# Bias additions, row statistics and mask transposes of a routed layer, placed anew

### What is the reference?

```python
def _L0_ffn_ref(hidden_states, W, b, A, B, gate_w, gate_b):
    RANKS = (8, 16, 32, 64)
    out = jnp.einsum('bsd,od->bso', hidden_states, W) + b
    x = hidden_states.reshape(-1, d_in)
    scores = x @ gate_w.T + gate_b
    probs = jax.nn.softmax(scores, axis=-1)
    routing_weights, selected = jax.lax.top_k(probs, TOPK)      # TOPK = 1
    ...                                                          # so the weight is 1
    lora_outputs = jnp.stack([x @ A[:r, :].T @ B[:, :r].T for r in RANKS], axis=1)
    sel = jnp.take_along_axis(lora_outputs, selected[:, :, None], axis=1)
    ...
    return out + final.reshape(bsz, seq, -1)

x = _layernorm(x + _L0_attn_ref(x, ...), axis=-1)
x = _layernorm(x + _L0_ffn_ref(x, ...), axis=-1)
x = _layernorm(x + _L1_attn_ref(x, ...), axis=-1)
x = _layernorm(x + _L1_ffn_ref(x, ...), axis=-1)
```

### Which lines change?

Three things are placed anew. The statistics of tiles 4 to 7 go from the end of the attention stage into the routed stage, behind the remainders of the first four turned tiles; the root, the inverse and the normalisation of those tiles follow later as well. TensorE runs the first base product before it turns tiles 4 to 7, turns back the second low-rank product and then the first masks, and turns the second masks behind the fifth base product instead of ahead of the first `lora`. The eight bias additions leave GpSimd and are VectorE's, two behind the normalisation, two behind the first `route`, four behind the fourth final sum. ScalarE's order follows: its copies of the query and key weights lie earlier, and the first final normalisation stands ahead of the upper part of the second masks.

```diff
                     dve.wait_ge(op, 8 * PAIRS - 8 + j + 1)
                     dve.tensor_tensor(keep.x[:, j, :], tail_bank(j), keep.x[:, j, :], ALU.add).then_inc(tail_read, 1)
-                    dve.wait_ge(tail_read, j + 1)
-                    keep.n1.stats(dve, j, keep.x[:, j, :])
+                    if j < 4:
+                        dve.wait_ge(tail_read, j + 1)
+                        keep.n1.stats(dve, j, keep.x[:, j, :])
...
# TensorE
                 down_rank(0)
-                turn_x1(4)
-                turn_x1(5)
                 base(0)
                 back(0)
-                turn_x1(6)
-                turn_x1(7)
+                for j in range(4, ST):
+                    turn_x1(j)
                 base(1)
                 down_rank(1)
                 base(2)
+                back(1)
                 turn_lo(0)
-                back(1)
                 base(3)
-                turn_lo(1)
                 for j in range(4):
                     lora(j)
                 for j in range(4, ST):
                     base(j)
+                    if j == 4:
+                        turn_lo(1)
                     lora(j)
...
# ScalarE
                 upper_x(0, 0)
-                n1.root(act, 4, ST, 1)
                 upper_x(1, 1)
...
                 w_copy(3)
+                act.copy(b_hh[:], bT2).then_inc(w_h, 1)
+                n1.root(act, 4, ST, 1)
+                qkv_copy(0, range(2))
                 act.wait_ge(n1.inv_ok, 4)
...
-                act.copy(b_hh[:], bT2).then_inc(w_h, 1)
                 ag_copy(0)
+                qkv_copy(0, range(2, DK))
                 for j in range(4, ST):
                     upper_x(j, j)
-                qkv_copy(0, range(DK))
-                qkv_copy(1, range(2))
+                qkv_copy(1, range(DK))
                 ag_copy(1)
                 upper_lo(0)
-                qkv_copy(1, range(2, DK))
+                n2.root(act, 0, 1, 0)
+                n2.root(act, 1, 2, 1)
+                normalise(0)
                 upper_lo(1)
-                n2.root(act, 0, 1, 0)
-                for j in range(1, 4):
+                for j in range(2, 4):
                     n2.root(act, j, j + 1, j)
                     normalise(j - 1)
...
# VectorE
+                def add_bias(j):
+                    dve.wait_ge(tr_ps, j + 1)
+                    dve.tensor_tensor(keep.x[:, j, :], keep.x[:, j, :], bias, ALU.add).then_inc(biased, 1)
...
+                for j in range(4):
+                    lower_x(j, j)
+                for j in range(4, ST):
+                    n1.stats(dve, j, keep.x[:, j, :])
                 n1.variance(dve, 4, ST)
-                lower_x(0, 0)
                 n1.inverse(dve, 4, ST, 1)
                 dve.wait_ge(n1.inv_ok, 3)
-                lower_x(1, 1)
                 n1.normalise(dve, 4, keep.x[:, 4, :])
-                lower_x(2, 2)
                 n1.normalise(dve, 5, keep.x[:, 5, :])
-                for j in range(3, ST):
+                dve.wait_ge(keep.small_in, 16)
+                for j in range(2):
+                    add_bias(j)
+                for j in range(4, ST):
                     lower_x(j, j)
-                dve.wait_ge(keep.small_in, 16)
                 route(0)
+                for j in range(2, 4):
+                    add_bias(j)
                 lower_lo(0)
                 route(1)
+                add(0)
+                add(1)
+                n2.inverse(dve, 0, 1, 0)
                 lower_lo(1)
-                add(0)
-                for j in range(1, 4):
+                for j in range(2, 4):
                     add(j)
                     n2.inverse(dve, j - 1, j, j - 1)
                 n2.inverse(dve, 3, 4, 3)
+                for j in range(4, ST):
+                    add_bias(j)
...
# GpSimd
                 pool.tensor_tensor(b_ll[:], bT2, b_hh[:].bitcast(F32), ALU.subtract).then_inc(w_l, 1)
-                for j in range(ST):
-                    pool.wait_ge(tr_ps, j + 1)
-                    pool.tensor_tensor(keep.x[:, j, :], keep.x[:, j, :], bias, ALU.add).then_inc(biased, 1)
```

### What did one profiled run look like?

One profiled execution on the slowest core, in us unless ns is written; L12 is line 12 of the kernel. 1 busy time (PEld: TensorE's weight loads), 2 busy tenths in 40 slices (PEclk: granted clock), 3 DMA queues, 4 the chain that ended last, 5 costly groups with the idle time before them and its releaser, 6 DMA issues. The chain is left out here.

```text
span 1547.3 us, 23953 instructions
## 1 busy us (share of the span) xinstructions
PE 1451.9 (94%) x8301; PEld 1021.0 (66%) x8301; DVE 905.1 (58%) x1361; ACT 807.5 (52%) x1731; POOL 533.6 (34%) x495
## 2 busy tenths in 40 slices
PE   5799999999999999999978987999999999999996
PEld 4566776766776776677646864555555548888885
DVE  4345554545554455555567637766666417877877
ACT  3555665555665655566443422556556565433433
POOL 0234444333444333444034134313131013444442
PEclk9799999999999999999989998999999999999999
DMA  5255445344445435434510045443435114000000
GB/s 184 67 44 39 48 50 45 39 49 38 40 47 52 35 47 43 37 47 41 86 55 1 1 55 69 57 55 51 59 45 100 46 43 189 1 1 0 1 28 28
DMA packets 46785, 75.90 MB, mean 49 GB/s; under 512 B 17664, under 2 KB 23296, under 8 KB 45824
## 3 DMA queue, kind: packets, MB, share of 16 engines
q1 hardware_dynamic: 42368, 64.54, 29.2%
q0 software_dynamic: 4352, 10.49, 5.0%
HBM read 42.49 MB, written 2.10 MB: 29 GB/s over the span
## 5 line engine op out<-in xcount | busy, mean ns | idle before, releaser
L737 DVE TENSOR_REDUCE nmax<-sc 128x1 f32<-128x128 f32 (+7 forms) x256 | 192.6, 753 | 150.8 <-PE sc L482 150.8
L1610 ACT ACTIVATE l_probs<-l_banks 128x512 f32<-128x512 f32 (+3 forms) x384 | 171.8, 493 | 134.9 <-PE l_banks L1554 84.3
L1650 DVE TENSOR_REDUCE pm<-l_sm 128x2 f32<-128x1024 f32 (+1 forms) x192 | 179.2, 957 | 102.1 <-PE l_sm L1529 63.8
L665 ACT COPY pt<-tb 128x512 f32<-128x512 f32 (+3 forms) x256 | 129.3, 505 | 198.5 <-PE tb L496 195.4
L657 ACT ACTIVATE probs<-sc,nmax 128x128 f32<-128x128 f32 (+7 forms) x256 | 190.6, 745 | 54.7 <-DVE nmax L737 54.5
L496 PE MATMUL tb<-ident,probs 128*128 128x128 f32 x1152 | 174.1, 276 | 2.8 <-DVE pt L745 1.2
L78 PE MATMUL sc<-k_h,q_h 128*128 128x512 f32 (+4 forms) x384 | 144.8, 377 | 14.4 <-DVE q_l L761 8.4
L1551 PE MATMUL l_banks<-qk_bufs 128*128 128x512 f32 (+3 forms) x384 | 143.9, 417 | 6.7 <-DMA qk_bufs<-mT 3.8
L78 PE MATMUL sc<-k_l,q_h 128*128 128x512 f32 (+4 forms) x384 | 132.0, 344 | 0.0
L78 PE MATMUL sc<-k_h,q_l 128*128 128x512 f32 (+4 forms) x384 | 131.9, 344 | 0.0
L520 PE MATMUL mb<-pt,ckv 128*64 128x512 f32 (+2 forms) x736 | 131.7, 493 | 0.0
(11 more groups left out here) (282 smaller groups left out, 3109.4 us busy)
## 6 DMA issues: line engine op xcount, KB each, us to landing
gated_late<-in_gated SPq DMA_DIRECT2D x11, 768.0 KB, 14.2
wout<-in_w_out SPq DMA_DIRECT2D x16, 512.0 KB, 7.2
late<-late SPq DMA_DIRECT2D x128, 64.0 KB, 2.0
rb<-rT SPq DMA_DIRECT2D x62, 128.0 KB, 8.8
qk_bufs<-late SPq DMA_DIRECT2D x96, 64.0 KB, 6.1
qk_bufs<-late POOLq DMA_DIRECT2D x96, 64.0 KB, 6.6
nope_t<-in_nope_by_dim SPq DMA_DIRECT2D x16, 192.0 KB, 5.6
late<-in_gated SPq DMA_DIRECT2D x3, 768.0 KB, 9.2
```

The costliest lines, as they stand in the source:

```text
L665: act.copy(pt[i // 4][:, e, j0:j0 + nb, (i % 4) * P:(i % 4 + 1) * P], tb[TB[g]][:, 0:nb, :]).then_inc(pt_act, 1)
L737: dve.tensor_reduce(nmax[:, n % 4:n % 4 + 1], row, axes, ALU.max, negate=True).then_inc(negmax, 1)
L1610: act.activation(probs[(NC * g + c) % RING][:, h, 0:w], banks[:, (E_STEPS * g + n) % SLOTS, 0:w], ACT.Exp).then_inc(exped, 1)
L1650: dve.tensor_reduce(pm[g % 2][:, :, s, i, half], slot(("m", g, n))[:, :, 0:w], AX.X, ALU.max, negate=True).then_inc(freed, 1)
```

### How fast was the old version?

| | before |
|---|---|
| median of 3 runs, us | 1548.15 (1544.55 to 1549.65) |
| profiled execution, us | 1549.18 |
| its span, us | 1547.3 |
| mean granted TensorE clock | 0.975 |
| PE busy | 1451.9 us (94%) |
| DVE busy | 905.1 us (58%) |
| ACT busy | 807.5 us (52%) |
| POOL busy | 533.6 us (34%) |

### Faster or slower?

The kernel needs nearly the same time, 0.34% less.

The change made the kernel faster: 1542.79 us median of 7 runs (1540.74 to 1545.53) against 1548.18 us (1544.55 to 1550.22), a ratio of 0.9966 with a 95% interval from 0.9955 to 0.9977. That is 5.4 us by the medians, and 3.6 to 7.0 us by the interval.

The account below looks back on a forecast made before the run. TensorE, held up by other engines at the handover, sets the pace from the first projection. Terms 3.4 + 4.1 + 2.3 + 1 - 3.5 gave 7 to 8 us gained, so 1540.5 us, range 1536 to 1546 us.

Parts of the forecast that it names:

- The handover: From latent attention to routed linear layer: TensorE's 4.5 us wait loses four tiles' statistics on VectorE, gaining 3.4 us.
- The long comparison: Routed stage, masks: a tiny VectorE comparison took 8.94 us, read as locked out by GpSimd, causing TensorE's 4.1 us wait.
- The slow clock behind the wait: Base product after the mask wait: it took 5.20 us against 2.88 us; 2.3 us should go with the wait.
- The 4.1 + 2.3 us: Routed stage on TensorE: 4.1 us of mask wait and 2.3 us of slow base product behind it should go.
- GpSimd is rid of the bias additions: Routed stage: without 10.06 us of additions GpSimd finishes query and key remainders sooner, in pieces; the 4.1 us wait should go.
- The mask turns behind one more product: Routed stage on TensorE: mask transposes stand behind one more product, helping remove the 4.1 us wait; no separate size.
- What VectorE gives back: After the first final sum: four bias additions, 2.8 us, and a mask remainder, 0.69 us, cost 3.5 us.
- some 10 us: Routed stage on TensorE: the fifth base product should start some 10 us earlier.
- the sum: Up to the first projection: 3.4 + 4.1 + 2.3 + 1 - 3.5 gives a gain of 7 to 8 us.
- a way to lose: Second mask turn, behind ScalarE's normalisation, stalls TensorE 3 us; with 9 us of such stalls the kernel ends at 1550.
- The feared wait of the additions for GpSimd: VectorE's bias additions and statistics, only in SBUF, wait for GpSimd; part of the 9 us of stalls ending at 1550.
- The gain reaches the end: Behind the first projection: TensorE sets the pace, so the 7 to 8 us gain should reach the kernel's end.

### Why was the prediction right, and where a step of it was not?

The main cause of the outcome is two waits of TensorE that went: the one at the handover between the stages fell from 4.5 to 1.1 us, and the one for the first masks from 4.1 us to none. The time from the start of the last attention products to the first projection fell by 6.9 us, from 64.80 to 57.89 us, and the kernel by 5.4 us, from 1548.18 to 1542.79 us. Of the 6.9 us, 3.9 us hang on the new place of the four statistics, and the rest of the change without it brought 3.0 us.

1. **The handover, forecast at 3.4 us: right.** TensorE's first turn of a tile came 3.4 us sooner (7.5 to 4.1 us from the start of the last attention products), its wait falling from 4.5 to 1.1 us. With only the statistics put back at the end of the attention stage, and all else of the change kept, the first projection came 3.9 us later and the kernel took 1546.43 us. So the statistics cost nothing in their new place, where TensorE has a low-rank product and a base product to run. With this part alone on the kernel before, the time was 1543.23 us and the first projection came 5.4 us sooner, more than the 3.4 us of the handover, because the wait for the first masks went as well. The new order of TensorE has its share: without it, TensorE waited 2.5 us for the tiles whose statistics had moved, and its second base product came only 1.1 us sooner.

2. **The long comparison holds TensorE up: right.** The masks hang on a comparison of 16 numbers a partition that took 8.94 us in the kernel before, and 8.88 us in a second trace of it. With nothing changed but a pause of GpSimd behind its bias additions it took 0.20 us, and the first projection came 4.4 us sooner (60.40 us against 64.80 us; the kernel 1545.37 us). The slow clock behind the wait belonged to it: the base product there took 5.20 us, at a mean granted clock of 0.54 over 828.8 to 834.0 us, and 3.01 us after the change. The 4.1 + 2.3 us forecast for this are in the traces; the pause alone brought 4.4 us of them, since the second masks were then waited for 2.9 us.

   The Trainium skill says on the page "SBUF — State Buffer", in "Who interferes with whom", that a VectorE instruction with both inputs in SBUF contends with a GpSimd instruction that reads SBUF, and that the one that issues first has the shared ports for its whole instruction. The traces agree where two multiplications of the masks, 0.37 us together when GpSimd rests, took 2.45 us beside it. By that rule alone the comparison would have waited for one GpSimd instruction at most, 1.26 us; it took 8.94 us, so the measurement decides.

3. **That it goes because GpSimd is rid of the bias additions: wrong.** This is the step that failed. With the eight additions put back on GpSimd and the rest of the change kept, GpSimd worked 20.6 us without a gap, and the comparison took 0.69 us; TensorE waited for no mask, and the first projection came 0.3 us later than with the change (1541.66 us for the kernel). With only the four statistics moved on the kernel before, the additions still on GpSimd, the comparison took 0.41 us. Nor is the earlier handover needed: with only the statistics put back and the rest of the change kept, the comparison took 0.88 us. So the earlier handover alone is enough, and so is the rest of the change without it. Moving the additions to VectorE gained nothing beside the rest; what it does alone on the kernel before was not measured. Why the comparison is long in the one order of work and short in the others stays open.

4. **The mask turns behind one more product: right in direction, small.** With their old places and the rest of the change the first projection came 0.85 us later (1544.34 us).

5. **What VectorE gives back, forecast at 3.5 us: right in kind, 4.3 us in size.** The fifth base product came 11.2 us sooner, where some 10 us were forecast; the first projection only 6.9 us sooner. VectorE's final sums, the additions of the products to the tiles, show where it went: the first came 11.5 us sooner than before, the third 9.3 us, the fifth 6.9 us. Between the first and the third stands the remainder of the second masks, 0.69 us as forecast, with 1.35 us of idle time ahead of it that the sum had at nothing. VectorE waited there for ScalarE's copy of these masks, which ScalarE makes only behind its normalisation of the first final tile (0.81 us). The prediction had named this order as a way to lose, at a stall of TensorE of 3 us; TensorE waited 1.6 us. With the masks turned earlier VectorE's idle time was the same 1.35 us, so it comes from ScalarE's order. Between the third sum and the fifth stand four bias additions, 2.49 us where 2.8 us were forecast; without them the first projection came 2.2 us sooner (1538.68 us). The feared wait of the additions for GpSimd is in the trace too: the first two took 3.46 us beside GpSimd's subtractions, at 806.25 us, where two others took 1.35 us. With the longer waits for tiles the clock fell again (0.67 as the mean granted clock over 833.8 to 838.2 us), and the sixth base product took 4.31 us instead of 2.98 us.

6. **The gain reaches the end: right as far as can be seen.** It was still 6.9 us at the start of the next stage. The medians show 5.4 us, with 3.6 to 7.0 us by the interval, where 7.7 us were forecast (1540.5 us; 1542.79 us measured). The stretch behind it, equal in all kernels tried, differs by up to 2.7 us between single executions. Nothing in the traces gives the gain back there, and I can't say more of the missing 1.5 us.

The sum forecast 7 to 8 us by the first projection, and 6.9 us were measured. That is in part luck: the largest part of it, the wait for the masks with the slow product behind it, went for a reason that the prediction didn't have (point 3).

### What carries over to other kernels?

Before a block whose engines start together, look at what the last engine still does that the next block doesn't need at once. Four statistics there cost 3.9 us, and nothing behind the next block's first products. Give the engine that waited something else to run first: where TensorE kept its old order, 2.5 us of waiting came back inside the block.

A tiny VectorE instruction that lasts many times its usual time beside a busy GpSimd is worth a test of its own: make GpSimd pause, and see what TensorE gains. Don't move work between the two engines for it until that is known; here the move bought nothing beside the rest of the change, and four of the moved additions cost 2.2 us where VectorE had become the pace.

### What did the runs show of the hardware that was not expected?

A VectorE instruction with both inputs in SBUF can be passed over by GpSimd again and again. In the kernel before the comparison began at 816.97 us, during the seventh bias addition, and ended at 825.91 us, just behind GpSimd's last instruction of that stretch, at 825.87 us. Seven further GpSimd instructions of 1.26 us went ahead of it; a second trace of that kernel repeats it, with 8.88 us. GpSimd in the kernel before, behind the bias additions:

```profile
818.37 5.06 POOL L1264 TENSOR_TENSOR qk_bufs<-late,qk_bufs 128x512 fp32r<-128x512 f32 x4
823.39 2.48 POOL L1264 TENSOR_TENSOR wk_l<-l_q,qk_bufs 128x512 fp32r<-128x512 f32 x2
```

The same comparison got in at the first change of instruction in every other kernel of this study: in 0.88 us with the change, 0.41 us with the handover alone, 0.69 us with the biases back on GpSimd, 0.89 us with the masks turned in their old places, 0.88 us with the last four bias additions left out and with the statistics put back, 0.20 us with the added pause. Each time GpSimd went on to its next instruction without a gap. How long ahead of the change of instruction it began doesn't tell them apart: 0.16 us in the run with the added pause, where it got in, 0.19 and 0.14 us in the two traces of the kernel before, where it didn't. The comparison for the second masks was passed over once as well, with the biases back on GpSimd: it began at 822.92 us, GpSimd began its next instruction at 823.26 us, and the comparison ended at 824.57 us, just behind that one, GpSimd's last, at 824.54 us. What decides this stays open; the added pause also changed what stood next in GpSimd's queue.

GpSimd pays as well where VectorE does get in: in the kernel after, four of its subtractions took 6.21 us beside VectorE's normalisations and bias additions, and four others 5.04 us beside the short mask instructions.

```profile
804.63 6.21 POOL L1276 TENSOR_TENSOR qk_bufs<-late,qk_bufs 128x512 fp32r<-128x512 f32 x4 [0.85 <-ACT qk_bufs L1103]
...
813.11 5.04 POOL L1276 TENSOR_TENSOR wk_l<-l_q,qk_bufs 128x512 fp32r<-128x512 f32 x4 [2.27 <-ACT qk_bufs L1103]
```
